# Transformer layer with attention and a ±1 feed-forward part: the first head's rows loaded later, the last projection split in two passes, chunks of neighbouring tokens

## The diff under test

Four things are changed together.

- The first head's rows are loaded in chunks 13 and 14, five transfers in each, and no longer one by one from chunk 6 on. Its values are copied by VectorE from the tile in SBUF (`v_kept`) and not loaded from HBM.
- The stores of the bound on the scores (`store_shift(0)`) are no longer waited for in `prepare`; the transfer that reads them, in `attend`, waits. ScalarE runs a small Exp at the end of `prepare`.
- Partition p of a chunk of 512 tokens holds tokens 4p to 4p + 3 in place of p, p + 128, p + 256 and p + 384. A transfer of x, of the rest's sums or of the result so has one piece of 4 KB per partition where it had four of 1 KB. The tables of RoPE are reordered to match.
- The last batch's projection loads the earlier heads during the last pass, into tiles of the feed-forward part that are done with, multiplies them without the last head, adds the last head's part from SBUF with 16 rows of Wo, and does so for two groups of rows at a time, in the order 2, 3, 0, 1. One addition takes a whole bank (512 columns), and one of the four sums of the rest is taken from SBUF.

```diff
-FIRST_HEAD_AT = 6
+FIRST_HEAD_AT = 13
...
+LAST_ORDER = (2, 3, 0, 1)
...
             def load_first(c):
                 if c == FIRST_HEAD_AT:
                     sp.wait_ge(k_rows_set, 1)
-                at = c - FIRST_HEAD_AT
-                if 0 <= at < LOADS - 2:
-                    load_rows(sp, scratch, 0, w["q_rows"][:, 0], w["k_rows"][:, 0], first_loaded, only=at)
-                if at == 1:
                     for w_half in range(2):
-                        row_of_bound(1, w_half, zero_row)
-                if at == 2:
-                    sp.wait_ge(ones_set, 1)
-                if at % 2 == 0 and 2 <= at < 2 + 2 * CB:
-                    r = at // 2 - 1
-                    v_src = scratch["v"].rearrange("c p (h t d) -> c p h t d", h=H, t=TT)
-                    sp.dma_start(w["v_ones"][:, 0, r * TT:(r + 1) * TT, 0:DH], v_src[r, :, 0]).then_inc(first_loaded, 16)
-                if at == 3:
+                        row_of_bound(1, fill[:], w_half, zero_row)
+                if FIRST_HEAD_AT <= c < FIRST_HEAD_AT + 2:
+                    load_rows(sp, scratch, 0, w["q_rows"][:, 0], w["k_rows"][:, 0], first_loaded, only=c - FIRST_HEAD_AT)
+                if c == FIRST_HEAD_AT + 1:
+                    sp.dma_start(w["xT_lo"][:].bitcast(F32).rearrange("p k n -> p (k n)"), scratch["xn"][0]).then_inc(first_x_loaded, 16)
+                if c == FFN_WEIGHTS_AT + 1:
                     sp.dma_start(bv[:], a["bv"].rearrange("(k p) -> p k", p=P), allow_slow_non_contiguous=True).then_inc(bias_loaded, 16)
                     sp.dma_start(bo[:], a["bo"].rearrange("(o n) -> o n", o=1).broadcast_to([P, D])).then_inc(bias_loaded, 16)
-                if at == 5:
-                    sp.dma_start(w["xT_lo"][:].bitcast(F32).rearrange("p k n -> p (k n)"), scratch["xn"][0]).then_inc(first_x_loaded, 16)
 
...
             for w_half in range(2):
-                row_of_bound(0, w_half, bound_row)
-            store_shift(0)
-
-            sp.wait_ge(first_loaded, 16 * (LOADS - 2 + CB))
-            sp.wait_ge(fill_stored, 2 * FILLS)
+                row_of_bound(0, bound_fill, w_half, bound_row)
+            store_shift(0, bound_fill, bound_stored)
+
...
+                    act.wait_ge(v_kept, min(c - 1, CB))
...
+            nc.scalar.activation(std[:, 0, 0:1], eps[:], ACT.Exp)
...
+                dve.wait_ge(v_done, 2 * NC)
+                nc.vector.tensor_scalar(bound_fill, fill[:].bitcast(F32), bcol[:, 0:1], None, ALU.add).then_inc(fill_ready, 1)
...
+                    nc.vector.tensor_copy(w["v_ones"][:, 0, (c - 1) * TT:c * TT, 0:DH], v_sb[:, (c - 1) % 2, 0]).then_inc(v_kept, 1)
             keep_norms(NC - 1)
...
+                sp.wait_ge(bound_stored, FILLS)
...
-        last_headsT = probs[:, :, 0:DT * C].rearrange("p r (k n) -> p r k n", k=DT)
-        last_y = probs[:, :, DT * C:DT * C + TT * D].rearrange("p r (t d) -> p r t d", t=TT)
+        last_headsT = h1_hi[:].bitcast(F32).rearrange("p (r k) n -> p r k n", k=DT)
+        last_y = h1_lo[:].bitcast(F32).rearrange("p (r t) (h d) -> p r t h d", r=CB, h=2)
+        wo_last = headsT[:, 0, 0:D]
+        y_last = probs[:, :, 0:TT * D]
 
...
+        x_src = a["x"].rearrange("b (r p t) d -> b r p t d", p=P, t=TT)
+        rest_out = scratch["rest"].rearrange("(b r p t) d -> b r p t d", b=B, p=P, t=TT)
...
+        y_out = out.rearrange("b (r p t) d -> b r p t d", p=P, t=TT)
+        last_banks = ((ps_s[:, 0, 0], ps_s[:, 0, 1]), (ps_s[:, 1, 0], ps_s[:, 1, 1]),
+                      (ps_f[:, 0], ps_f[:, 1]), (ps_y[:].rearrange("p t d -> p (t d)"), ps_o[:]))
...
+
+            def load_last(k, rows):
+                src = scratch["heads"].rearrange("(b k p) (r n) -> b k p r n", b=B, p=P, n=C)[B - 1, k, 0:rows]
+                sp.dma_start(last_headsT[0:rows, :, k], src).then_inc(last_loaded[k], 16)
+
+            def begin_last():
+                for u in range(2):
+                    sp.wait_ge(heads_stored[u], 16 * CB * ((G - H // 2) // 2 + 1))
+                    sp.sem_inc(turn_begun, 1)
+                sp.wait_ge(rest_stored, 16 * PASSES)
+                sp.sem_inc(turn_begun, 1)
+                sp.wait_ge(group_done, number_of(PASSES - 1, THIRD, 0))
+                sp.sem_inc(turn_begun, 1)
+                load_last(0, P)
+                for c in range(CB):
+                    sp.dma_start(wo_last[32 * c:32 * c + DH], a["Wo"][D - DH:D]).then_inc(last_loaded[0], 16)
+                for r in range(CB - 1):
+                    sp.dma_start(last_y[:, r].rearrange("p t h d -> p (t h) d"), rest_out[B - 1, r]).then_inc(last_y_loaded, 16)
+
+            def end_last():
+                sp.wait_ge(heads_stored[0], 16 * CB * (G // 2 + 1))
+                sp.sem_inc(turn_begun, 1)
+                sp.wait_ge(heads_stored[1], 16 * CB * (G // 2))
+                sp.sem_inc(turn_begun, 1)
+                load_last(1, P - DH)
 
             def one_pass(b, r, last):
...
+                    if j == HEADS - 1 and last:
+                        begin_last()
...
+                if last:
+                    end_last()
+                    return
...
             sp.sem_inc(v_loaded[0], 16 * CB)
+            sp.wait_ge(bound_stored, FILLS)
+            sp.sem_inc(turn_begun, 1)
...
-            sp.wait_ge(rest_stored, 16 * (PASSES + 1))
-            for u in range(2):
-                sp.wait_ge(heads_stored[u], 16 * CB * (G // 2 + 1))
-            for r in range(CB):
-                sp.dma_start(last_headsT[:, r], heads_src[B - 1, r]).then_inc(last_loaded[r], 16)
-                sp.dma_start(last_y[:, r], rest_out[B - 1, r]).then_inc(last_loaded[r], 16)
-            for r in range(CB):
-                sp.wait_ge(last_ready, TT * (r + 1))
-                sp.dma_start(y_out[B - 1, r], last_y[:, r]).then_inc(y_stored, 16)
+            for r in LAST_ORDER:
+                sp.wait_ge(last_ready[r], 2)
+                sp.sem_inc(turn_begun, 1)
+                sp.dma_start(y_out[B - 1, r], y_last[:, r].rearrange("p (t d) -> p t d", t=TT)).then_inc(y_stored, 16)
             sp.wait_ge(y_stored, 16 * (NC + 1))
 
...
-            pe.wait_ge(raw_ready, G + 2)
-            for r in range(CB):
-                pe.wait_ge(last_loaded[r], 32)
+            pe.wait_ge(last_loaded[0], 16 * (1 + CB))
+
+            def project_last(r, bank, k):
+
+                rows = slice(0, P if k < DT - 1 else P - DH)
+                for n in range(2):
+                    t = 2 * bank + n
+                    nc.tensor.matmul(last_banks[r][bank][:, n * D:(n + 1) * D], last_headsT[rows, r, k, t * P:(t + 1) * P], wo[rows, k],
+                                     start=(n == 0 and k == 0), stop=False)
+
+            def last_head(first, second):
+
                 for t in range(TT):
-                    if r > 0:
-                        pe.wait_ge(last_ready, TT * (r - 1) + t + 1)
-                    bank = (ps_f[:, 0, 0:D], ps_f[:, 1, 0:D], ps_y[:, 0], ps_o[:, 0:D])[t]
-                    for k in range(DT):
-                        last = nc.tensor.matmul(bank, last_headsT[:, r, k, t * P:(t + 1) * P], wo[:, k], start=(k == 0), stop=(k == DT - 1))
-                    last.then_inc(last_done, 1)
+                    for r in (first, second):
+                        at, n = slice(32 * r, 32 * r + DH), t % 2
+                        last = nc.tensor.matmul(last_banks[r][t // 2][:, n * D:(n + 1) * D], heads[at, 1, t * P:(t + 1) * P], wo_last[at],
+                                                start=False, stop=n == 1)
+                        if n == 1:
+                            last.then_inc(last_done[r], 1)
+
+            for first, second in (LAST_ORDER[:2], LAST_ORDER[2:]):
+                for k in range(DT):
+                    for r in (first, second):
+                        for bank in range(2):
+                            if (first, r, bank, k) == (LAST_ORDER[0], CB - 1, 1, 0):
+                                pe.wait_ge(raw_ready, G + 2)
+                            if (first, r, bank, k) == (LAST_ORDER[0], first, 0, DT - 1):
+                                pe.wait_ge(last_loaded[1], 16)
+                            project_last(r, bank, k)
+                if first == LAST_ORDER[0]:
+                    pe.wait_ge(heads_ready, G)
+                last_head(first, second)
 
...
-            for r in range(CB):
-                for t in range(TT):
-                    bank = (ps_f[:, 0, 0:D], ps_f[:, 1, 0:D], ps_y[:, 0], ps_o[:, 0:D])[t]
-                    dve.wait_ge(last_done, TT * r + t + 1)
-                    nc.vector.tensor_tensor(last_y[:, r, t], bank, last_y[:, r, t], ALU.add).then_inc(last_ready, 1)
+            dve.wait_ge(group_used, 2 * number_of(PASSES, FIRST, 0))
+            dve.wait_ge(last_y_loaded, 16 * (CB - 1))
+            for first, second in (LAST_ORDER[:2], LAST_ORDER[2:]):
+                for bank in range(2):
+                    for r in (first, second):
+                        dve.wait_ge(last_done[r], bank + 1)
```

(80 more changed lines are left out.)

## What the kernel has to compute

```python
# x: (4, 2048, 256) f32; 16 heads of 16 numbers
xn = layernorm(x)
q, k = rope(split(xn @ Wq + bq)), rope(split(xn @ Wk + bk))     # angles by the token's number
v = split(xn @ Wv + bv)
weights = softmax(q @ k.T / sqrt(256))                          # over 2048 keys, per head
attn = merge(weights @ v) @ Wo + bo
h = concatenate([xn, -xn])                                      # K0, K1, K2: matrices of +1 and -1
h = relu(s0 * (h @ K0)) * 2
h = relu(s1 * (h @ K1)) * 2
return x + attn + s2 * (h @ K2)
```

## The kernel as it stood

| | |
|---|---|
| time, median of 3 (lowest to highest) | 2652.44 us (2651.83 to 2652.5) |
| profiled execution, own time / span | 2653.31 us / 2651.5 us |
| PE busy, share of the span | 2574.1 us, 97% |
| ACT busy | 2099.2 us, 79% |
| DVE / POOL busy | 977.0 us, 37% / 299.5 us, 11% |
| DMA packets, volume | 235414, 211.83 MB |
| chain that ended last | PE 89%, issue 1% |

### One profiled run, no edit

How to read it: one execution, slowest core, us unless ns; L and a number is a source line. 1 busy time by engine, 2 the same in 40 slices (tenths; PEclk the granted TensorE clock), 3 DMA queues, 4 the chain that set the end, 5 groups by cost and what they waited for, 6 DMA issues and landing times.

```text
span 2651.5 us, 49117 instructions
## 1 busy us (share of the span) xinstructions
PE 2574.1 (97%) x20679; PEld 1337.6 (50%) x20679; DVE 977.0 (37%) x1669; ACT 2099.2 (79%) x2341; POOL 299.5 (11%) x268
## 2 busy tenths in 40 slices
PE   7887999999999999999999999999999999999997
PEld 5664454544445454545445454545445454545444
DVE  7774233243423332233423332233423332233422
ACT  6885888888888878787887878787887878787883
POOL 6774000000000000000000000000000000000000
PEclk9998999999999999999999999999999999999998
DMA  8995111121212122122212122122212112122203
GB/s 280 301 295 164 41 48 55 45 60 53 58 46 72 46 61 65 52 68 60 77 46 76 47 60 65 52 69 61 77 46 74 49 54 71 51 70 61 77 26 115
DMA packets 235414, 211.83 MB, mean 80 GB/s; under 512 B 146860, under 2 KB 191676, under 8 KB 228792
## 3 DMA queue, kind: packets, MB, share of 16 engines
q1 hardware_dynamic: 226744, 200.29, 25.5%
q10 hardware_dynamic: 8448, 8.39, 1.0%
HBM read 132.06 MB, written 76.55 MB: 79 GB/s over the span
## 4 chain that ended last, share of the span: by engine, by line
PE 89%; issue 1%; DMA 0%; DVE 0%; ACT 0%; SPq 0%; POOLq 0%; POOL 0%; PEldq 0%; ACTq 0%
PE ps_o L1012 36%; PE ps_f L1045 27%; PE ps_s L999 24%; PE ps_y L1058 2%; PE ps_f L1095 0%; DMA probs<-rest_sum_d 0%; PE ps_y L1095 0%; PE ps_o L1095 0%; ACT probs L979 0%; DVE sums L1133 0%; DMA heads_t<-heads 0%; DVE h_lo L1168 0%; POOLq L821 0%; DVE raw L1157 0%; ACT L979 0%
## 5 line engine op out<-in xcount | busy, mean ns | idle before, releaser
L979 ACT ACTIVATE probs<-ps_s 128x1024 f32<-128x1024 f32 x2048 | 1929.8, 1033 | 445.6 <-PE ps_s L999 443.5
L1012 PE MATMUL ps_o<-probs,v_ones 128*32 128x512 f32 x8192 | 1011.4, 600 | 0.0
L999 PE MATMUL ps_s<-q_rows,k_rows 50*128 50x512 f32 x4096 | 868.7, 439 | 6.7 <-SPq L948 5.4
L999 PEld LDWEIGHTS ps_s<-q_rows,k_rows 50*128 50x128 f32 x4096 | 365.9, 184 | 675.6 <-ACT probs L979 601.5
L1012 PEld LDWEIGHTS ps_o<-probs,v_ones 128*32 128x32 f32 x8192 | 201.2, 109 | 417.3 <-issue 294.7
L1045 PE MATMUL ps_f<-h_hi,ffn_w 64*128 64x512 f32 x2048 | 409.2, 393 | 0.0
L1045 PE MATMUL ps_f<-h_lo,ffn_w 64*128 64x512 f32 x2048 | 408.2, 391 | 0.0
L1157 DVE COPY raw<-ps_f 128x512 f32<-128x512 f32 x256 | 164.8, 686 | 560.6 <-PE ps_f L1045 560.6
L1112 POOL TENSOR_TENSOR heads<-heads,sums 128x512 f32<-128x512 f32 x64 | 82.2, 1284 | 2141.0 <-DVE sums L1133 2141.0
L1133 DVE RECIPROCAL sums<-sums 128x128 f32<-128x128 f32 x256 | 226.6, 923 | 1.7
L1045 PEld LDWEIGHTS ps_f<-h_lo,ffn_w 64*128 64x128 f32 x2048 | 198.0, 187 | 34.7
(11 more groups left out here) (105 smaller groups left out, 1376.2 us busy)
## 6 DMA issues: line engine op xcount, KB each, us to landing
k_rows<-k_parts SPq DMA_DIRECT2D x128, 256.0 KB
q_rows<-q_parts SPq DMA_DIRECT2D x384, 64.0 KB
q_parts<-parts SPq DMA_DIRECT2D x32, 512.0 KB, 8.5
k_parts<-parts SPq DMA_DIRECT2D x32, 512.0 KB, 8.5
k_rows<-k_parts SPq DMA_DIRECT2D x128, 128.0 KB
x_chunk<-in_x ACTq DMA_DIRECT2D x16, 512.0 KB, 9.5
xn_d<-xn_t SPq DMA_DIRECT2D x16, 512.0 KB, 9.1
v_heads<-v_sb SPq DMA_DIRECT2D x16, 512.0 KB, 8.1
```

The lines of the kernel that those rows point to most:

```text
L979: nc.scalar.activation(probs[:, s % PBUF, half * 2 * C:(half + 1) * 2 * C], ps_s[:, half].rearrange("p c n -> p (c n)"), ACT.Exp, scale=SC ...
L999: last = nc.tensor.matmul(ps_s[:, half, w], k_rows[rows, u, t * P:(t + 1) * P], q_rows[rows, u, half], start=True, stop=True)
L1012: last = nc.tensor.matmul(ps_o[32 * c:32 * c + 2 * DH], v_ones[:, u, t], probs[:, s % PBUF, c * C:(c + 1) * C], start=(t == 0), stop=(t == ...
```

## On the chip

Run time stayed within half a per cent, down by 0.22%.

The changed kernel takes 2645.93 us (median, 2644.79 to 2647.85) against 2652.15 us (2651.2 to 2653.31) of the kernel before in the same rounds: ratio 0.9978, 95% interval 0.997 to 0.9985. That is 6.2 us less, where 19.5 were forecast; 2645.93 lies above the stated range of 2625 to 2642. The profiled execution's span is 2644.1 us, 7.4 us less than before.

What follows compares the result with a forecast made beforehand. The prediction took the transfers to bound the preparation (DMA share 1.01) and the matrix engine to be busy through the middle. It summed 5 + 2.5 + 12 = 19.5 us less, to 2633 us, range 2625 to 2642.

Steps and rivals of the forecast that it cites:

- The end: After the last weighing: multiplying earlier heads while the last is normalised fills PE's idle time; 12 us less.
- The bursts: In the preparation: ten row loads in two bursts of five issues may take back 1 to 3 us.
- The transfers saved: In the preparation: four value loads dropped and pieces of x lengthened from 1 KB to 4 KB; 5 us less.
- The boundary: Between preparation and first scores: the bound's four stores no longer have to land; 2.5 us less.
- The long middle: Between preparation and end, matrix engine busy almost without a gap: keeps its work and should keep its time.

## Review

### Why the prediction was wrong: the end paid as forecast, the bursts of row loads took most of it back

The kernel went from 2652.15 to 2645.93 us, where 2633 (2625 to 2642) had been forecast. The main cause of the gain is the new end; the main cause of the gap to the forecast is that the first head's row loads (its rows of q and k, ten transfers) stand in two bursts of five between the stores of the preparation. With these loads spread again, one per chunk, and all else changed, the kernel took 2637.97 us, 8.0 us less, and inside the forecast range. With both bursts moved early, to chunks 6 and 7, it took 2646.19 us, as if they had not been moved, and 8.2 us more than the spread loads in the same rounds. So it is the bundling that costs, not the late place.

- **The end: 12 us less were forecast, and that was right.** The step was that the heads already stored are multiplied while the last head is still being normalised, and that the last head is added from SBUF. In the traces the time from the last weighing to the end of the kernel went from 36.5 to 23.5 us, and with the old end put back the kernel took 2657.87 us, 11.9 us more. TensorE's idle time of 15.7 us is gone, and with it the low clock: over 2620 to 2630 us the granted clock is 1.00 (2.4 GHz), where it was 0.50 (1.2 GHz) in the idle time before the change and 0.67 on average over the ten microseconds behind it. The products of the last head, with 16 rows, were put at 2 to 3.4 us for eight; they took 2.0, where eight with all 128 rows take 3.6 (sixteen took 7.18): in the trace two of them, on different rows of the array, begin 0.01 us apart and run side by side. The early loads did not delay the last head: it was ready 6.5 us after the last weighing before and after the change.
- **The bursts: 1 to 3 us were forecast, 8.0 were measured. This is the step that failed.** The forecast's sum even left these 1 to 3 us out: it added 5, 2.5 and 12 to 19.5 us, where 16.5 to 18.5 would follow. The price counted only the issues in the queue, at 0.5 us each (0.60 to 0.93 were measured). The bytes themselves cost little: with the loads left out the kernel took 2635.42 us, only 2.5 us less than with the spread ones. Two things were missed. While the queue issues the two zero rows of the bound and five row loads, from 183.34 to 189.0 us, it issues no store of 512 KB, and the DMA share of 185 to 190 us is 0.58, where it is 0.95 with one load per chunk. What this gap costs by itself was not tested. And a row load is spread over few DMA engines: in the first burst up to four of the 8 KB pieces of the rows of k run at a time and then two, in the second mostly two. The stores of k issued from 189 to 215 us landed after 13.1 us (median), where it was 8.2 us with the loads spread, and ScalarE waits for a free buffer of parts (the split q or k that is stored next), once for 8.71 us. Cut into pieces of eight rows, the same bytes ran up to eight at a time, these stores landed after 9.5 us and the kernel took 2641.9 us, 4.0 us less, with 14 more issues (the ratios' intervals overlap a little, but all its executions were faster than all of the changed kernel). So the small number of engines makes about half of the loss; that the stores queue behind the pile on these engines is argued from this, not seen. The Trainium skill, "DMA: Bandwidth & Descriptors", in the section on why a DMA increments its semaphore by 16, states how the number of engines is chosen: the largest number up to 16 that divides the slowest dimension of source and destination. By that rule the two loads of k in a burst have 4 and 2 engines and, when cut, 8. The traces agree with it, with up to four and then two pieces of 8 KB at a time in the first burst and up to eight when cut; in the second burst, among the stores, no more than three ran at a time.
- **The transfers saved: 5 us were forecast, 1.5 were found.** The 5 us had no sum behind them. With the row loads spread as before, the last stores of k were issued at 221.70 us instead of 223.15. The longer pieces of x did lower the packets' time (in the queue that loads x, 46 ns for 1 KB before and 159 ns for 4 KB after, at the median, which makes 3 us on 16 engines). But with the old order of tokens put back beside spread loads the kernel took 2638.98 us against 2637.97. The intervals tell this 1.0 us neither from nothing nor from 3 us. The very small pieces of the values, 64 bytes, took 11 ns each, so the four loads had cost the engines 1.4 us (2048 pieces on 16 engines) in all. The high DMA share was read as a bound on which every byte saved counts, and of 4.5 us of packets' time 1.5 came back. That the loops through the stores' buffers set the pace, so that a load beside them is worth less than its packets' time, would explain it; no run isolates it.
- **The lead in the middle was a trap.** At the store of the values of chunk 12, at 182.83 us, the changed kernel was 4.5 us ahead. About half of that was the seven row loads that it had yet to do: with those done in the old places the same store was issued at 185.25 us, 2.1 us ahead of the kernel before, and the lead at the last stores of k was 1.5 us.
- **The boundary: 2.5 us less were forecast, 1.3 were found.** VectorE ends at 237.22 us and the scores begin at 240.83, 3.6 us later instead of 4.9. The bound's stores are no longer waited for, but the last stores of k, issued until 231.39 us in a queue where such a store takes 8.3 us to land at the median, are. That these set the new end of the wait was not tested.
- **The long middle: no change was forecast, and that was right**: from the first scores to the end of the last weighing it took 2379.4 us before and 2379.7 us after.

Added up, with the transfers and the bursts taken from the kernel with spread loads: 1.5 us less for the transfers, 8.0 more for the bursts, 1.3 less at the boundary and 13.0 less at the end give 7.8 us less; the two profiled spans differ by 7.4.

### What to carry to other kernels

A transfer of few rows costs little bandwidth and can yet hold up a stream of large ones when several stand together in one queue (2.5 us spread, 10.5 us in two bursts here): slip them one by one between the large ones, or shape them so that they use more DMA engines. A DMA share near 1.0 does not say that all the packets' time saved is time saved (1.5 us of 4.5 here); look at which store's buffer the engines wait for. When a change postpones work, compare the two traces behind the place where all of it is done, not before.

### What the runs showed of the hardware

- How many pieces of a transfer from SyncE's queue ran at a time went with its leading index: row loads with a leading index of four or two over 32 and 16 rows of 8 KB ran at most four and then two pieces at a time in the first burst, pieces of eight rows up to eight. A piece of 8 KB took 0.31 us (median) with two or four at a time, and with up to eight 0.62 us in the first burst and 0.41 in the second.
- A transfer of 512 KB that stands behind such a burst lands late: the load of x right behind the second burst took 16.1 us to land, and 9.7 us where the row loads were spread.
- Products with 16 rows on two different groups of 16 rows of the array begin 0.01 us apart, and 16 entries of them take 2.0 us; with 128 rows, 32 entries take 7.18 us, so 16 about 3.6.
